# A half-sample shifted spectral transform with its input folded twice, and four moves in the schedule around it

## What was changed

The transform's angles are shifted by half a sample, and the rows of x and of the weights are put in a folded order. With it, x is folded twice, and each of its four products per tile takes one part of 128 rows where it took two. VectorE makes the folds, ScalarE the high parts. Pairs of VectorE operations become one over two buffers. The low operand of the next product comes ahead of s's products. In the last tile of stage A, the first ReLU of the MLP comes ahead of the squares of S. The folding of MLP weights is spread otherwise over the tiles of stage A. Decoding begins at a later step of the MLP tiles. In the first FFN tile the odd spectra are loaded and formed earlier. In the last tile, a separate buffer holds the last hidden values, VectorE makes their product and low part, GpSimd normalises the rows of the tile before, and VectorE those of the last block.

```diff
+FOLDS = ("x_sum", "x_dif", "x_re0", "x_re1", "x_im0", "x_im1")
...
-POOL_C = {1: Z_STEPS[:3], 2: Z_STEPS[3:6], 3: Z_STEPS[6:10], 5: Z_STEPS[10:13], 6: Z_STEPS[13:16], 7: Z_STEPS[16:]}
-IFFT_AFTER = {8: [0], 9: [1], 10: [2, 3]}
+POOL_C = {1: Z_STEPS[:3], 2: Z_STEPS[3:6], 3: Z_STEPS[6:10], 4: Z_STEPS[10:13], 5: Z_STEPS[13:16], 6: Z_STEPS[16:]}
+IFFT_AFTER = {8: [0], 9: [1, 2], 10: [3]}
...
-DVE_C_LATE = {5: ["zlo0"], 8: ["zlo1"]}
+DVE_C_LATE = {5: ["zlo0"], 7: ["zlo1"]}
...
-    return range(4 * (t - 1) + 2 * p, 4 * (t - 1) + 2 * p + 2) if t in (1, 2) else range(0)
+    return range(2 * (t - 1) + p, 2 * (t - 1) + p + 1) if t in (1, 2) else range(4 + 2 * p, 6 + 2 * p) if t == 3 else range(0)
...
 def decoded_at(t, j):
-    i = WORDS_A_TILE * (t - 1) + j // 2
-    return i if t in (1, 2) and 0 <= j < 2 * WORDS_A_TILE and i < NI else None
+    first, count, j0 = {1: (0, 6, 2), 2: (6, 5, 4)}.get(t, (0, 0, 0))
+    i = (j - j0) // 2
+    return first + i if 0 <= i < count else None
...
+            def load_spectra(t):
+                load_u(t - 1, 0)
+                load_g(t - 1, 0)
+                sp.wait_ge(pool_b, GB.at(t, "z_ir0"))
+                load_g(t - 1, 1)
+                sp.wait_ge(pool_b, GB.at(t, Z_DONE[0]))
+                load_u(t - 1, 1)
+                sp.wait_ge(pool_b, GB.at(t, Z_DONE[1]))
...
                     evacuate(t, 12 * p + 11)
+                    if (t, p) == (NT - 1, 1):
+                        relu(0, 0)
                     act.wait_ge(dve_a, VA.at(t, "tfix0" if p == 0 else "t_i1"))
...
-            ffn(NT - 1, False, TURN)
-            hidden_hi(NT - 1, NI - 1, False)
+            ffn(NT - 1, False, TURN, True)
+            act.wait_ge(dve_c, VC.at(NT - 1, f"gate{NI - 1}_{KT - 1}"))
+            nc.scalar.activation(last_h, acc(NI - 1, 0), ACT.Silu).then_inc(last_silu, 1)
+            act.wait_ge(last_mul, 1)
+            act.wait_ge(pe_c, PC.at(NT - 1, f"dn{NI - 4}"))
+            nc.scalar.activation(hid_c(NI - 1)[:, 0], last_h, ACT.Copy).then_inc(last_hi, 1)
+            act.wait_ge(dve_c, VC.at(NT - 1, "aggr3"))
+            nc.scalar.activation(std[:, :], mv[:, :, 1], ACT.Sqrt, bias=consts[:, C_EPS:C_EPS + 1]).then_inc(rows_std, 1)
+            act.wait_ge(rows_rstd, 1)
...
-            def half_steps(t, name):
-                op = ALU.add if name == "sum" else ALU.subtract
-                for k in range(KH):
-                    a, b, rest = stage[:, k], stage[:, KH + k], act_h[:, :]
-                    tt(xs[:, 0, k], a, b, op).then_inc(dve_a, VA.step(f"{name}_hi{k}"))
-                    dve.wait_ge(dve_a, VA.at(t, f"{name}_hi{k}"))
-                    tt(rest, a, xs[:, 0, k].bitcast(F32), ALU.subtract).then_inc(dve_a, VA.step(f"{name}_rest{k}"))
-                    dve.wait_ge(dve_a, VA.at(t, f"{name}_rest{k}"))
-                    tt(xs[:, 1, k], rest, b, op).then_inc(dve_a, VA.step(f"{name}_lo{k}"))
+            def fold_x(after, inc):
+                tt(fx[:, 0:2], stage[:, 0:2], stage[:, 2:4], ALU.add).then_inc(*inc("x_sum"))
+                tt(fx[:, 2:4], stage[:, 0:2], stage[:, 2:4], ALU.subtract).then_inc(*inc("x_dif"))
+                re0, re1, im0, im1 = x_folded(0, 0), x_folded(1, 0), x_folded(0, 1), x_folded(1, 1)
+                s0, s1, d0, d1 = (fx[:, k] for k in range(KT))
+                after("x_dif")
+                tt(re0, s0, s1, ALU.add).then_inc(*inc("x_re0"))
+                tt(re1, s0, s1, ALU.subtract).then_inc(*inc("x_re1"))
+                after("x_re1")
+                tt(im0, d0, d1, ALU.subtract).then_inc(*inc("x_im0"))
+                tt(im1, d0, d1, ALU.add).then_inc(*inc("x_im1"))
...
-                tt(W[0], qr, kr, ALU.mult).then_inc(dve_a, did("qk_rr"))
-                tt(W[1], qi, ki, ALU.mult).then_inc(dve_a, did("qk_ii"))
...
+                tt(wrk[:, 0:3:2], one(qr), k2, ALU.mult).then_inc(dve_a, did("qr_k"))
+                tt(wrk[:, 1:4:2], one(qi), k2, ALU.mult).then_inc(dve_a, did("qi_k"))
...
+            ffn(NT - 1, False, True)
+            dve.wait_ge(dve_c, VC.at(NT - 1, f"up{NI - 1}_{KT - 1}"))
+            dve.wait_ge(last_silu, 1)
+            tt(last_h, last_h, acc(NI - 1, 1), ALU.mult).then_inc(last_mul, 1)
+            dve.wait_ge(last_hi, 1)
+            tt(hid_c(NI - 1)[:, 1], last_h, hid_c(NI - 1)[:, 0].bitcast(F32), ALU.subtract).then_inc(last_lo, 1)
...
+            nc.vector.tensor_scalar(y_c[:, KT - 1], y_c[:, KT - 1], mv[:, KT - 1, 0:1], rstd[:, KT - 1:KT], ALU.subtract,
+                                    ALU.mult).then_inc(fin_last, 1)
...
-                    parts = KH if n % (2 * NSIG) // 2 == X_ else KT
+                    parts = 1 if n % (2 * NSIG) // 2 == X_ else KT
...
-        angle = 2 * np.pi * np.outer(n, 2 * r + p) / D
+        angle = 2 * np.pi * np.outer(n + 0.5, 2 * r + p) / D
...
+def folded_order():
+    n = np.arange(P)
+    return np.concatenate([n, HALF - 1 - n, D - 1 - n, HALF + n])
```

More of the change, by code:

```diff
@@ L111, in a_names @@
     for p in range(2):
+        dve += FOLDS if p == 1 else []
         for n in range(12 * p, 12 * p + 11):
             act.append(f"ev{n}")
+            if n == a_slot(X_, p, 1):
+                act += [f"xhi{1 - p}{c}" for c in range(2)]
         if p == 1:
@@ L116, in a_names @@
         act += [f"ev{12 * p + 11}", f"sq_r{p}", f"sq_i{p}"]
-        dve += [f"{n}{p}" for n in ("qk_rr", "qk_ii", "qk_ri", "qk_ir", "c1r", "c1i")]
+        dve += [f"{n}{p}" for n in ("qr_k", "qi_k", "c1r", "c1i")]
         dve += ["c1fix0"] if p == 0 else []
-        dve += [f"{n}{p}" for n in ("v_rr", "v_ii", "v_ri", "v_ir", "c2r", "c2i")]
+        dve += [f"{n}{p}" for n in ("cr_v", "ci_v", "c2r", "c2i")]
         dve += ["c2fix0"] if p == 0 else []
-        dve += [f"{n}{p}" for n in ("scan_r", "scan_i", "carry_r", "carry_i", "xh_r", "xh_i")]
-        dve += [f"dif_{n}{k}" for k in range(KH) for n in HALF_STEPS] if p == 0 else []
-        dve += [f"{n}{p}" for n in ("s_rr", "s_ii", "s_ri", "s_ir", "t_r", "t_i")]
+        dve += [f"{n}{p}" for n in ("scan_r", "scan_i", "carry", "xh")]
+        dve += [f"xlo1{c}" for c in range(2)] if p == 0 else [f"rlo{k}" for k in range(KT)]
+        dve += [f"{n}{p}" for n in ("sr_x", "si_x", "t_r", "t_i")]
         dve += ["tfix0"] if p == 0 else []
[L125 to L130, removed]
+        dve += ["pow0", "u_r0", "ufix0", "u_i0", "ux0"] if p == 0 else ["pow1", "u1", "ux1"]
+    dve += [f"xlo0{c}" for c in range(2)]
     return pe, act, dve
@@ L252, in build @@
         rhs = sb("rhs", [P, 2, KT, TT], F32R)
+        with nc.sbuf_tensor("fx", [P, KT, TT], F32) as fx:
+            pass
         hid = sb("hid", [P, 2, 2, TT], F32R)
@@ L267, in build @@
         mv = sb("mv", [P, KT, 2])
+        mv_rows = sb("mv_rows", [P, KT, 2])
+        rstd_rows = sb("rstd_rows", [P, KT])
         std = sb("std", [P, KT])
@@ L355, in build @@
         y_c = ev[:, 0:KT]
+        last_h = acc(NI - 2, 0)
         def y_b(s):
@@ L495, in _ @@
             sp.wait_ge(pe_b, PB.at(NT - 1, "tr3"))
[L496 to L499, removed]
+            load_spectra(NT)
             load_x1(1)
@@ L509, in _, with c_tile @@
             load_residual(0)
-            def c_tile(t):
+            def c_tile(t, last=False):
                 for s in range(KT):
-                    sp.wait_ge(dve_c, VC.at(t, f"norm{s}"))
+                    sp.wait_ge(*((rows_norm, s + 1) if last else (dve_c, VC.at(t, f"norm{s}"))))
                     sp.dma_start(out_v[bass.ds(t - 1, 1), s].rearrange("a q n -> (a q) n"), wrk[:, s]).then_inc(st_out, 16)
@@ L623, in gated, with ffn @@
                 tt(h[:, 1], act_h[:, :], h[:, 0].bitcast(F32), ALU.subtract).then_inc(pool_c, GC.step(f"lo{j}"))
-            def ffn(t, beside):
+            def ffn(t, beside, last=False):
                 for j in range(NI):
@@ L629, in ffn @@
                     if j:
-                        gated(t, j - 1, steps[:1] if len(steps) > 1 else [])
-                        if len(steps) > 1:
+                        gated(t, j - 1, steps[:1] if j > 1 and len(steps) > 1 else [])
+                        if j > 1 and len(steps) > 1:
                             steps = steps[1:]
                     spectra(NT, steps)
-                gated(t, NI - 1)
+                if not last:
+                    gated(t, NI - 1)
             ffn(0, POOL_C)
-            with pool.Fori(1, NT) as t:
+            with pool.Fori(1, NT - 1) as t:
                 ffn(t, {})
+            ffn(NT - 1, {}, True)
+            pool.wait_ge(rows_rstd, 1)
+            for s in range(KT):
+                nc.gpsimd.tensor_scalar(wrk[:, s], wrk[:, s], mv_rows[:, s, 0:1], rstd_rows[:, s:s + 1], ALU.subtract, ALU.mult
+                                        ).then_inc(rows_norm, 1)
         @block.scalar
@@ L678, in _ @@
                     nc.scalar.activation(gus[:, :], gus16[:, :], ACT.Copy, scale=FP4_BIAS).then_inc(gu_scaled, 1)
+            for c in range(2):
+                act.wait_ge(x0_fold, len(FOLDS))
```

(162 more changed lines are left out.)

87 lines of the change are left out of this document (40 added, 47 removed).

## The computation

```python
x_hat = fft(x)
q, k, v = x @ Wq, fft(x @ Wk), fft(x @ Wv)
attn = jnp.cumsum(jnp.conj(fft(q)) * k * v, axis=-2)
x_hat = x_hat + attn
source_inv, source_f, target = jnp.conj(fft(x @ Ws)), fft(x @ Ws), fft(x @ Wt)
t_args = source_inv * x_hat
tr = jnp.concatenate([t_args.real, t_args.imag], axis=-1)
h = jax.nn.relu(tr @ W1 + b1) @ W2 + b2
transformed = jax.lax.complex(h[..., :d], h[..., d:])
x_hat = x_hat + target * transformed - source_f * t_args
x1 = layernorm(x + jnp.real(jnp.fft.ifft(x_hat, axis=-1)))
gate, up = split(x1 @ dequant_fp4(gate_up).T)
y = (silu(gate) * up) @ dequant_fp4(down).T
out = layernorm(x1 + y / sqrt(mean(y * y) + 1e-6))
```

## The kernel as it stood

| | before |
|---|---|
| median of 3 runs | 975.8 us (975.33 to 976.14) |
| the profiled execution: its own time, its span | 975.67 us, 973.8 us |
| TensorE busy | 941.1 us (97%), 4320 matmuls |
| VectorE busy | 692.3 us (71%) |
| ScalarE busy | 409.5 us (42%) |
| GpSimd busy | 241.9 us (25%) |
| the chain of waits that ended last | TensorE 79%, VectorE 10%, GpSimd 4%, ScalarE 2% |
| a 512 KB load of MLP weights, issue to landing | 5.0 us |
| mean granted TensorE clock | 0.997 of full |

### Profiler output for the unedited kernel

One profiled execution on the slowest core, in us unless ns is written; L12 is line 12 of the kernel. 1 busy time (PEld: TensorE's weight loads), 2 busy tenths in 40 slices (PEclk: granted clock), 3 DMA queues, 4 the chain that ended last, 5 costly groups with the idle time before them and its releaser, 6 DMA issues.

```text
span 973.8 us, 12845 instructions
## 1 busy us (share of the span) xinstructions
PE 941.1 (97%) x4320; PEld 775.7 (80%) x4320; DVE 692.3 (71%) x1121; ACT 409.5 (42%) x683; POOL 241.9 (25%) x199
## 2 busy tenths in 40 slices
PE   6999999999999999999999999999999999999994
PEld 6988887887888888788788888887877877877873
DVE  7977899888886637964895521247678688688695
ACT  5522324233244434343443342244436644545545
POOL 1200000000002105600650054008833333343342
PEclk9999999999999999999999999999999999999998
DMA  7103132032217502551362157420113003002002
GB/s 260 47 7 145 65 151 108 14 137 108 108 66 283 212 23 109 193 206 66 128 218 97 43 175 282 147 87 1 44 44 130 1 1 130 0 0 86 1 1 86
DMA packets 34317, 97.66 MB, mean 100 GB/s; under 512 B 3552, under 2 KB 5728, under 8 KB 33376
## 3 DMA queue, kind: packets, MB, share of 16 engines
q1 hardware_dynamic: 20160, 51.49, 14.6%
q10 hardware_dynamic: 9504, 28.84, 8.3%
q0 software_dynamic: 4608, 16.78, 4.7%
HBM read 64.59 MB, written 32.51 MB: 100 GB/s over the span
## 4 chain that ended last, share of the span: by engine, by line
PE 79%; DVE 10%; POOL 4%; issue 3%; ACT 2%; DMA 1%; ACTq 0%; DVEq 0%; SPq 0%; POOLq 0%
PE ps L1434 22%; PE ps L1436 22%; PE ps L1435 22%; PE ps L1590 7%; PE ps L1591 7%; DVE hid L1286 1%; POOL arena L623 1%; DVE praw L1246 1%; DVE praw L1317 1%; DVE praw L1244 1%; POOL act_h L619 1%; DVE dn_out L1266 1%; DVE praw L1241 1%; POOL wrk L536 1%; DMA ev<-wT_d 1%
## 5 line engine op out<-in xcount | busy, mean ns | idle before, releaser
L1317 DVE SCALAR_TENSOR_TENSOR praw<-ps,gus,praw 128x512 f32<-128x512 f32 x264 | 183.0, 744 | 60.7 <-PE ps L1591 57.5
L1434 PE MATMUL ps<-rhs,arena 128*128 128x512 f32 x576 | 224.8, 390 | 1.2 <-DVE rhs L1169 0.9
L1436 PE MATMUL ps<-rhs,arena 128*128 128x512 f32 x576 | 224.3, 389 | 0.0
L1435 PE MATMUL ps<-rhs,arena 128*128 128x512 f32 x576 | 224.3, 389 | 0.0
L1286 DVE TENSOR_TENSOR hid<-act_h,hid 128x512 fp32r<-128x512 f32 x64 | 53.8, 840 | 146.3 <-ACT hid L781 146.3
L1590 PE MATMUL ps<-rhs,arena 128*128 128x512 f32 x352 | 139.2, 395 | 3.0 <-DVE rhs L1280 2.5
L1591 PE MATMUL ps<-rhs,arena 128*128 128x512 f32 x352 | 137.2, 390 | 0.0
L1434 PEld LDWEIGHTS ps<-rhs,arena 128*128 128x128 f32 x576 | 108.1, 188 | 24.6 <-DVE rhs L1169 1.7
L1436 PEld LDWEIGHTS ps<-rhs,arena 128*128 128x128 f32 x576 | 108.1, 188 | 22.9
L1435 PEld LDWEIGHTS ps<-rhs,arena 128*128 128x128 f32 x576 | 108.2, 188 | 22.0
L698 ACT ACTIVATE ev<-ps 128x512 f32<-128x512 f32 x96 | 57.2, 599 | 147.6 <-PE ps L1436 125.5
(11 more groups left out here) (169 smaller groups left out, 1429.7 us busy)
## 6 DMA issues: line engine op xcount, KB each, us to landing
praw<-w_d POOLq DMA_DIRECT2D x18, 512.0 KB, 5.0
wrk<-w_d POOLq DMA_DIRECT2D x14, 512.0 KB, 4.4
gu_d<-gu_out ACTq DMA_DIRECT2D x11, 512.0 KB, 2.9
dn_d<-dn_out ACTq DMA_DIRECT2D x11, 512.0 KB, 2.9
arena<-gu_d ACTq DMA_DIRECT2D x11, 512.0 KB, 3.7
arena<-dn_d ACTq DMA_DIRECT2D x11, 512.0 KB, 4.7
stage<-xT_d SPq DMA_DIRECT2D x4, 1024.0 KB, 4.8
spill_t<-wrk SPq DMA_DIRECT2D x8, 512.0 KB, 3.1
```

What stands on the lines that cost most here:

```text
L1317: stt(acc(j, i), ps[:, bank[first][name, j, g]], gus[:, 2 * j + i, g:g + 1], acc(j, i), ALU.mult, ALU.add).then_inc(dve_c, VC.step(f"{name ...
L1434: nc.tensor.matmul(o, w_h, x_h, start=first, stop=False)
L1435: nc.tensor.matmul(o, w_h, x_l, start=False, stop=False)
L1436: return nc.tensor.matmul(o, w_l, x_h, start=False, stop=last)
```

## Measured

Run time went down by 1.0%.

The kernel after takes 965.7 us (median of 4 runs, 964.50 to 966.79) where the one before took 975.6 us (the median with a fourth run; the three above gave 975.8): the ratio is 0.990 (95% interval 0.988 to 0.992). The change gives 9.9 us; 16.3 us had been forecast, and 965.7 us lies above the stated range.

What follows compares the result with a forecast made beforehand. TensorE was taken to bound the kernel where the change acts, busy throughout 80 to 160 us; 10.9 + 0.9 + 1.3 + 1.5 + 2.3 + 0.4 - 1.0 = 16.3 us saved gave 959.5 us, range 956.5 to 963.0.

Steps and rivals of the forecast that it cites:

- 48 matmuls less: Stage A: the shifted transform needs one 128-row part instead of two, taking 48 matmuls away at 0.227 us, 10.9 us saved.
- TensorE's two waits for the low operand: Stage A: the wait for the low operand goes, as its subtraction now precedes S's products; 0.9 us saved.
- the two that the forecast counted: VectorE's work on x: six folds and two remainders replace twelve half steps, staying under TensorE's time.
- the late weight blocks: First MLP tile: blocks 8 and 9 are loaded only then, because folds come later; 1 us of waiting expected.
- the forecast's other terms: All savings forecast apart from the late weight blocks: 10.9 + 0.9 + 1.3 + 1.5 + 2.3 + 0.4 us.
- The landing: Loads of weight blocks 8 and 9: 5.0 us to land, on which the 1 us of waiting was based.
- The inverse transform: The wait for zz goes, with the odd spectra loaded earlier; 1.3 us saved.
- Decoding: Waits for hid beside decoding, 2.4 us: 1.5 us of them taken off.
- The end: Last tile: 2.3 us off the wait for the last remainder, about 0.4 us off the last row block's normalisation.
- The strongest way to the other side: Late weight blocks and x's fold stall TensorE over 4 us in every tile, ending near 977 us; chance of slower 0.02.

## Afterwards

### Why the prediction missed its size

**What was right: 48 matmuls less, at 0.227 us each, 10.9 us.** Stage A got 12.9 us shorter between the same two matmuls, where the forecast had 10.9 us for the matmuls and 0.9 us for TensorE's two waits for the low operand. With x's products made twice, so that the 48 came back and nothing else changed, the kernel took 11.4 us more, and stage A 11.2 us more in the trace. The other 1.7 us are for the most part the two waits: at each of them two starts lay 0.83 and 0.34 us apart in place of 0.227 us, 1.4 us in all. The forecast put their end down to the subtraction that now comes ahead of S's products. Either of two parts does it: with the folds put back, and that subtraction still ahead, the waits were gone, and they were gone too in the kernel before with nothing but the late folds. VectorE has four remainders of x in a tile, not the two that the forecast counted; TensorE was busy through all of 41 to 270 us even so.

**The main cause of the miss: 1 us was put down for the late weight blocks, and they cost 6 to 7 us.** The change folds the first MLP weight blocks later and writes the low parts of blocks 6 and 7 behind the last spectral product of stage A. Those two subtractions release the buffers of blocks 8 and 9. So their loads go out at 280.57 us, and TensorE asks for block 8 at 286.44 us. It stands until 291.17 us, 4.73 us, and then makes twelve matmuls at the half clock, 2.5 us more. With nothing but the folds put back, the kernel took 958.5 us instead of 965.7 us (5.9 us less by the ratios to before on the same chip); with only the two subtractions moved ahead, 960.2 us (4.4 us less).

With the folds put back the whole change gives 15.8 us, where the forecast's other terms add up to 17.3 us. So of the 6.4 us that are missing about 4.9 us are the late blocks, beyond the 1 us allowed, and about 1.5 us the remaining terms, which missed to both sides (below).

The forecast had found this place. Its 1 us of waiting rested on a landing time that was too short, and left out two more terms:

- *The landing.* The forecast took 5.0 us, the median of the profile. At this point the spill of u (512 KB) and the load of the next operand (1 MB) are under way; the DMA engines are at 0.98 of their time and 388 GB/s from 284 to 288 us. Block 8 is there 7.2 us after its issue, and block 9, issued 0.6 us behind it, 7.9 us after its own. Three more weight blocks follow behind them from 283.22 us. GpSimd's and SyncE's timelines of the kernel after:

```profile
280.57 1.13 POOL L561 DMA_DIRECT2D praw<-w_d  x2 [38.88 <-DVE arena L1138]
283.22 1.57 POOL L561 DMA_DIRECT2D wrk<-w_d  x3 [1.52 <-DMA spill_u<-wrk]
279.70 0.33 SPq L454 DMA_DIRECT2D spill_u<-wrk  x1
280.07 0.43 SPq L463 DMA_DIRECT2D stage<-spill_t  x1
```

  The Trainium skill (DMA: Bandwidth & Descriptors, Queues, rings and completion order) says that each DMA engine takes turns between the queues that have work for it, packet by packet. The trace agrees in so far as the blocks took 7.2 and 7.9 us among the others against a median of 4.0 us for loads into the same buffers; the turns themselves it doesn't show. The trace of the kernel before had such times too. All its loads of weight blocks together read:

```profile
DMA to landing us min/median/max: 3.4/4.5/7.9
```

  The longest is the last of five blocks that it issues one behind another from 293.23 us, at this same point of the MLP.
- *The work behind the landing.* The forecast had no figure for it. Folding, high part and low part of a block follow, and they are ordered by pairs: VectorE folds block 9 before it writes the low part of block 8, and ScalarE, which works in order, has the high part of block 9 ahead of the ReLU that frees TensorE's bank. The timeline of the kernel after, VectorE, ScalarE and weight loads together:

```profile
289.02 0.43 DVE L1132 TENSOR_TENSOR praw<-praw 128x256 f32<-128x256 f32 x1 [0.53 <-DMA praw<-w_d]
289.36 0.42 DVE L1133 TENSOR_TENSOR praw<-praw 128x256 f32<-128x256 f32 x1
289.70 1.47 DVE L1138 TENSOR_TENSOR arena<-praw,arena 128x512 fp32r<-128x512 f32 x2
289.81 0.63 ACT L732 ACTIVATE arena<-praw 128x512 fp32r<-128x512 f32 x1 [0.66 <-DVE praw L1133]
290.35 0.67 ACT L767 ACTIVATE act_h<-ps,consts 128x512 f32<-128x512 f32 x1
291.13 0.29 PEld L1500 LDWEIGHTS ps<-rhs,arena 128*128 128x128 f32 x1 [5.12 <-DVE arena L1138]
```

  TensorE needs the low part of block 8 only, done at about 290.4 us, and goes on at 291.13 us, just after the ReLU (290.35 + 0.67 = 291.02). The profile names VectorE, whose pair ends last in the list; by these times the ReLU ended the wait. So block 9, which this product doesn't read, sets its start through ScalarE's order. The order of the instructions is the kernel's own; that the ReLU ended the wait rests on the times alone, as no run moved it.
- *The clock.* The forecast had no term for it. The granted clock fell from 1.00 to 0.50 behind the idle 4.73 us. With 20 unread matmuls put into the gap the clock stayed at 1.00, with the DMA engines as busy as before (0.98), so it was TensorE's idleness and not the traffic (the kernel's time fell by 1.3 us only, and the intervals overlap). After the 1.8 us that were left idle there, matmuls again started 0.227 us apart. This agrees with the Trainium skill (TensorE: Matmul & The Clock Gate, What's actually happening), by which the array's clock is set by how busy TensorE has been and has two levels, 1.2 and 2.4 GHz.

The late folds don't cost this by themselves. Put alone into the kernel before they changed nothing (974.1 against 975.1 us). There the loads go out 9.6 us ahead of their use, not 5.9 us. In the kernel after, the subtractions for the next operand, which must wait for stage A's last product, come ahead of the products with S, and so do the first hidden values ahead of the squares; everything behind them, the two releasing subtractions too, is later. The late folds alone were neutral and the rest without them gave 15.8 us; together they shut the margin. Which share either part of the reordering has wasn't tried.

**The inverse transform, 1.3 us: the wait went, and came back elsewhere.** The odd spectra are formed earlier and TensorE no longer waits for zz. But the spectra are GpSimd's, which also writes the low parts of the hidden values and is busy for 34.8 of the 35 us from 657 to 692 us; TensorE waits for those 0.87, 0.84 and 0.49 us in the first FFN tile, where it waited 0.31 us before. The FFN up to its last gate matmul takes 296.7 us after and 296.6 us before. No run isolates it, the traces alone tell it.

**Decoding, 1.5 us forecast, 0.9 us found.** Three waits for hid of 2.4 us in all became one of 1.5 us. This and the end are read from the two traces too.

**The end, 2.7 us forecast, 2.8 us found.** In the kernel before TensorE stood twice in the last products, 0.85 and 1.21 us, for GpSimd's low part, and in the kernel after it has no such wait; the last block's normalisation on VectorE takes 0.55 us.

**The strongest way to the other side**, a stall of over 4 us in every tile of stage A from the late blocks and the folding of x, didn't come: TensorE is busy through all of 41 to 270 us.

The sum again, from the cuts of the traces: 0.7 (the start, which no term had; stage A's first matmul starts at 40.7 to 41.4 us in the traces of the kernel after and of those made from it, and at 41.7 us in the kernel before and 41.1 us in the same with the late folds, so it varies by as much where nothing of it was changed) + 12.9 - 6.0 - 0.1 + 2.8 = 10.3 us of span, against 16.3 us forecast. The MLP's 6.0 us are the 7.2 us of the late blocks less 1.2 us gained there; with the folds put back this stretch took 361.7 us, 1.0 us less than before.

### What to carry to other kernels

When work is moved later, follow what its end releases, a transfer above all, and count the time from issue to need, not only the engine's own load. Take the landing time from a stretch with the same traffic, not the median of the whole profile. A stall of TensorE of some microseconds is to be priced with the slower matmuls behind it, which no busy share shows.

### What the runs showed of the hardware

- Of two 512 KB loads issued 0.6 us apart beside a 1 MB load and a 512 KB spill, the first took 6.7 to 7.3 us and the second 7.4 to 9.5 us from issue to landing, in two executions of the kernel after and one with the gap filled. The DMA engines were all but full there (0.98 from 284 to 288 us in the first trace). The median for that buffer in the kernel after is 4.0 us.
- Behind a TensorE gap of 4.73 us twelve matmuls of 512 columns took 5.25 us (eleven of them 0.427 us each, start to start), behind one of 4.28 us nine took 3.72 us; behind gaps of 1.8 us and less in this stage none did.
- GpSimd's TENSOR_SCALAR with two scalars per partition on 128 x 512 float32 takes about 2.1 us (8.26 us for four, below, from the timeline of the kernel after), where its TENSOR_TENSOR takes 1.3 us and VectorE's TENSOR_SCALAR 0.55 us. It ended at 958.12 us, ahead of VectorE's work on the last block.

```profile
949.86 8.26 POOL L663 TENSOR_SCALAR wrk<-wrk,mv_rows,rstd_rows 128x512 f32<-128x512 f32 x4 [3.14 <-DVE rstd_rows L1448]
...
960.01 0.55 DVE L1487 TENSOR_SCALAR ev<-ev,mv,rstd 128x512 f32<-128x512 f32 x1
```
